# A decoder layer on one core: routing of a pair moved between the two minima, prologue reordered, biased rows moved on GpSimd

## The diff under test

On VectorE, `router_bias`, `router_max` and the first instruction of `route` now stand ahead of `cross_min(s, 1)`, the rest of `route` (now `route_key`) behind it; they stood behind the rotations. `norm_means(s - 1, 2)` follows `router_norm` at once. In the last steps this puts the routing ahead of expert tiles 0 to 3. On ScalarE `routing` moves from the end of the step to behind `cross_probs(s, 1)`, in step 16 to behind tile 1. On GpSimd `powers(s - 1, 2)` goes ahead of the scatter, and `with_bias(s)` ahead of `powers(s + 1, 1)`. In the prologue some loads, products and norms change places, the folded weights load through SyncE's queue, and VectorE makes the first rotated keys while GpSimd makes the queries.

```diff
@@ -279,6 +279,11 @@
                 tab[0:1, bass.ds(turn * TW, RING)], engines=(engine,), min_val=0, max_val=most,
                 skip_runtime_bounds_check_because="experts are clamped to E - 1, and a tile ends with its region at most")[1]
 
+        def rotated_part(eng, t, dst, done):
+            for c in range(HALF):
+                a = eng.tensor_tensor(dst[:, c].rearrange("p g t -> p (g t)"), t[:, 0, c], t[:, 1, 1 - c], ALU.add)
+            a.then_inc(done, 1)
+
         block = stack.enter_context(nc.Block())
 
 
@@ -306,8 +311,9 @@
             load_x(0, 0)
             sp.dma_start(cst[:, 0:K_COS], consts[:, 0:K_COS]).then_inc(l_ident, 16)
             sp.dma_start(wrt[:, :], w_router).then_inc(l_router, 16)
+            load_x(1, 1)
             sp.dma_start(cst[:, K_COS:], consts[:, K_COS:]).then_inc(l_cst, 16)
-            load_x(1, 1)
+            sp.dma_start(wfold[:, :, :, :].rearrange("p a c m -> p (a c m)"), w_fold).then_inc(l_fold, 16)
             sp.dma_start(wout[:, :, :].rearrange("p c m -> p (c m)"), w_out).then_inc(l_out, 16)
             sp.dma_start(bfold[:, :], b_fold).then_inc(l_bfold, 16)
             sp.dma_start(bout[:, :], b_out.to_broadcast([T, DX])).then_inc(l_bout, 16)
@@ -599,16 +605,16 @@
             pe.wait_ge(a_self, 1)
             first_product(0, 0)
             first_product(0, 1)
+            first_transposes(1)
             pe.wait_ge(a_vr, 1)
             first_v(0)
-            first_transposes(1)
             pe.wait_ge(l_fold, 16)
             fold_weights(0)
             first_scores(0)
             first_product(1, 0)
             first_product(1, 1)
+            first_probs_T(0)
             router_out()
-            first_probs_T(0)
             first_y(0)
             pe.wait_ge(a_fold, 1)
             pe.wait_ge(a_wor, 1)
@@ -627,7 +633,6 @@
         def _(act):
             act.dma_start(wself[:, :, :, :].rearrange("p a c m -> p (a c m)"), w_self).then_inc(l_self, 16)
             act.dma_start(wval[:, :, :].rearrange("p c m -> p (c m)"), w_value).then_inc(l_value, 16)
-            act.dma_start(wfold[:, :, :, :].rearrange("p a c m -> p (a c m)"), w_fold).then_inc(l_fold, 16)
             act.wait_ge(l_self, 16)
             act.activation(wself[:, 0], wself[:, 0], ACT.Copy, scale=-SCALE).then_inc(a_self, 1)
 
@@ -738,6 +743,8 @@
                         tile_norm(0, n)
                     for n in range(4):
                         tile(0, n)
+                        if n == 1:
+                            routing(s - 1)
                 if isinstance(s, int) and s == NP + 1:
                     tile(0, 6)
                 if live(s + 1):
@@ -750,6 +757,9 @@
                     evacuate(h1T[:, :, :, :], ps_T, pe_h1T, s + 3, pe_v, s + 2, a_h1T)
                 if live(s):
                     cross_probs(s, 1)
+                if live(s - 1) and not (isinstance(s, int) and s == NP):
+                    routing(s - 1)
+                if live(s):
                     for g in range(G):
                         evacuate(xpT[:, g], ps_xpT[g], pe_xpT, s * G + g + 1, pe_z, s * HALF, a_xpT)
                     evacuate(zT[:, 0], ps_z[0], pe_z, s * HALF + 1, pe_o, s, a_z)
@@ -761,16 +771,14 @@
                     values(s + 2, k)
                 if live(s + 1):
                     evacuate(h2T[:, :, :, :], ps_T, pe_h2T, s + 2, pe_qt, (s + 1) * HALF, a_h2T)
-                if live(s - 1):
-                    routing(s - 1)
                 if isinstance(s, int) and s == NP:
                     tile(0, 4)
                     tile(0, 5)
 
             norm(0, 0, 0, h1, lambda g: xs[:, 0, g, E:], a_h1, pe_h1T)
             evacuate(h1T[:, :, :, :], ps_T, pe_h1T, 1, pe_v, 0, a_h1T)
+            norm(1, 0, 1, h1, lambda g: xs[:, 1, g, E:], a_h1, pe_h1T)
             router_values()
-            norm(1, 0, 1, h1, lambda g: xs[:, 1, g, E:], a_h1, pe_h1T)
             values(0, 0)
             evacuate(h1T[:, :, :, :], ps_T, pe_h1T, 2, pe_v, 1, a_h1T)
             fold_queries()
@@ -901,8 +909,9 @@
                 wait(dve, a_er, p * G)
                 dve.tensor_tensor(dif[:, :, :], lg[:, :, :], mxr[:, :, :].to_broadcast([T, G, E]), ALU.subtract
                                   ).then_inc(d_dif, 1)
+
+            def route_key(p):
                 dve.wait_ge(d_dif, p + 1)
-
                 dve.scalar_tensor_tensor(out=key[:, :, :], in0=dif[:, :, :], scalar=0.0, in1=falling,
                                          op0=ALU.is_ge, op1=ALU.mult).then_inc(d_key, 1)
                 dve.wait_ge(d_key, p + 1)
@@ -1036,12 +1045,11 @@
 
                     cross_residual(s - 1, 1 - k, 16 + (half - 1 + k) * 16 * G)
                     router_norm(s - 1, 1 - k)
+                    norm_means(s - 1, 2)
                 if live(s + 2):
                     deviation(s + 2, k)
                 if live(s + 1):
                     first_min(s + 1)
-                if isinstance(s, int) and s == NP:
-                    norm_means(s - 1, 2)
                 if live(s - 2):
                     route_rows(s - 2, k)
                     route_row(s - 2, k)
@@ -1049,10 +1057,14 @@
                     cross_min(s, 0)
                 if live(s + 1):
                     first_sum(s + 1)
+                if live(s - 1):
+                    router_bias(s - 1, 1 - k)
+                    router_max(s - 1)
+                    route(s - 1)
                 if live(s):
                     cross_min(s, 1)
-                if live(s - 1) and not (isinstance(s, int) and s == NP):
-                    norm_means(s - 1, 2)
+                if live(s - 1):
+                    route_key(s - 1)
                 if live(s + 1):
                     first_residual(s + 1, 1 - k)
                 if live(s):
@@ -1071,10 +1083,6 @@
                     starts.extend(table(tab_b, 0, mybir.EngineType.DVE, (E - 1) * D))
                     for n in range(4):
                         tile(0, n, 16, starts)
-                if live(s - 1):
-                    router_bias(s - 1, 1 - k)
-                    router_max(s - 1)
-                    route(s - 1)
                 if live(s + 3):
                     first_norm(s + 3, 1 - k, (half + k) * 16 + 32)
                     norm_means(s + 3, 0)
@@ -1083,15 +1091,17 @@
 
             first_norm(0, 0, 16)
             norm_means(0, 0)
-            centred_router()
             dve.wait_ge(d_mv[0], 1)
             first_norm(1, 1, 16)
             norm_means(1, 0)
+            centred_router()
             own_constants()
             deviation(0, 0)
+            deviation(1, 1)
             rotate(0, 0)
             rotate(0, 1)
-            deviation(1, 1)
+            dve.wait_ge(d_tk, 1)
+            rotated_part(dve, tk, kr, g_k)
             first_min(0)
             rotate(1, 0)
             rotate(1, 1)
@@ -1145,10 +1155,7 @@
                 for t, dst, ready, done in ((tq, qr, d_tq, g_q), (tk, kr, d_tk, g_k)):
                     wait(pool, ready, p + 1)
                     wait(pool, pe_s, p)
-                    for c in range(HALF):
-                        a = pool.tensor_tensor(dst[:, c].rearrange("p g t -> p (g t)"), t[:, 0, c], t[:, 1, 1 - c],
-                                               ALU.add)
-                    a.then_inc(done, 1)
+                    rotated_part(pool, t, dst, done)
 
             def with_bias(p, slot):
                 wait(pool, d_x1, p + 1)
@@ -1191,19 +1198,17 @@
             def step(s, k, half):
                 if live(s + 2):
                     powers(s + 2, 0, k)
-                if isinstance(s, int) and s == NP:
+                if live(s - 1):
                     powers(s - 1, 2, 1 - k)
                 if live(s - 2):
 
                     scatter(s - 2, k, 16 + (half - 1) * 16 * G)
-                if live(s - 1) and not (isinstance(s, int) and s == NP):
-                    powers(s - 1, 2, 1 - k)
-                if live(s + 1):
-                    powers(s + 1, 1, 1 - k)
                 if live(s):
                     if isinstance(s, int) and s == 0:
                         pool.wait_ge(d_bvo, 1)
                     with_bias(s, k)
+                if live(s + 1):
+                    powers(s + 1, 1, 1 - k)
                 if live(s + 2):
                     rotated(s + 2)
                 if isinstance(s, int) and s == NP:
@@ -1213,7 +1218,8 @@
             powers(0, 0, 0)
             pool.wait_ge(g_rs[0], 1)
             powers(1, 0, 1)
-            rotated(0)
+            pool.wait_ge(d_tq, 1)
+            rotated_part(pool, tq, qr, g_q)
             padding_rows(0)
             padding_rows(1)
             rotated(1)
```

## The program it belongs to

```python
x = x + attn(layernorm(x))       # causal, one softmax over 256 channels, per-head q, k, v weights, rotary q and k
x = x + xattn(ctx, ctx, layernorm(x), Wk, Wv, bv, Wq, bq, Wo, bo)     # softmax over 375 context rows
logits = layernorm(x) @ router_w.T + router_b
idx, w = argmax(logits), softmax(logits)[idx]
x = x + w * (layernorm(x) @ expert_w[idx].T + expert_b[idx])
```

## The kernel as it stood

| | before |
|---|---|
| time, median of 3 runs | 342.91 us (342.32 to 343.01) |
| the profiled execution's own time | 340.42 us |
| its span in the trace | 338.6 us |
| TensorE busy | 301.7 us, 89% |
| VectorE busy | 241.8 us, 71% |
| ScalarE busy | 182.6 us, 54% |
| GpSimd busy | 199.3 us, 59% |
| mean granted clock of TensorE | 0.977 |
| TensorE busy from 30 to 282 us | 238.7 of 252.0 us |

### Profiler output for the unedited kernel

The page is one execution under the profiler, slowest core; times in us unless marked ns, Lnnn a source line. Parts: engine busy times, 40 slices in busy tenths (PEclk is TensorE's granted clock), DMA queues, the critical chain, the costliest instruction groups (busy, mean ns, idle before and its releaser), DMA issues.

```text
span 338.6 us, 7376 instructions
## 1 busy us (share of the span) xinstructions
PE 301.7 (89%) x1850; PEld 255.0 (75%) x1851; DVE 241.8 (71%) x802; ACT 182.6 (54%) x577; POOL 199.3 (59%) x383
## 2 busy tenths in 40 slices
PE   8898999999899989998998999999988876698960
PEld 8786989788787969796978888797967654476750
DVE  1453569797878788796978797987874656777770
ACT  2527565556656655655555556666554355366630
POOL 2641536575665848484757566584833644677772
PEclk9999999999999999999999999999999979799995
DMA  7663686151525333352615151533330054367620
GB/s 273 258 197 130 247 339 211 39 203 57 184 55 184 80 158 115 136 172 77 207 41 204 55 184 55 184 91 152 117 125 3 28 142 136 115 200 204 202 89 16
DMA packets 16279, 47.92 MB, mean 142 GB/s; under 512 B 2712, under 2 KB 11017, under 8 KB 13954
## 3 DMA queue, kind: packets, MB, share of 16 engines
q1 hardware_dynamic: 12322, 37.39, 32.8%
q0 software_dynamic: 3504, 8.96, 7.9%
q10 hardware_dynamic: 432, 1.33, 1.0%
HBM read 38.72 MB, written 9.38 MB: 142 GB/s over the span
## 4 chain that ended last, share of the span: by engine, by line
PE 56%; DVE 22%; issue 10%; DMA 4%; ACT 3%; POOL 2%; DVEq 1%; SPq 1%; POOLq 1%; ACTq 0%
PE bank L424 12%; PE bank L527 7%; PE bank L441 6%; PE bank L449 5%; PE bank L412 5%; DVE lg L888 4%; PE bank L356 4%; DVE st L796 3%; PE bank L392 3%; PE bank L378 3%; PE bank L368 2%; PE bank L347 2%; DMA xs<-in_x 2%; DVE x L854 2%; PE bank L431 2%
## 5 line engine op out<-in xcount | busy, mean ns | idle before, releaser
L1171 POOL DMA_INDIRECT routed_rows<-rowx,pos x32 | 32.0, 999 | 48.9 <-DVE pos L931 40.5
L424 PE MATMUL bank<-cx,qt 128*112 128x375 f32 x128 | 44.0, 486 | 6.6 <-DVE rowx L877 4.5
L441 PE MATMUL bank<-xpT,cx 128*128 128x112 f32 x384 | 45.4, 275 | 0.8 <-DVE x L854 0.8
L441 PEld LDWEIGHTS bank<-xpT,cx 128*128 128x128 f32 x384 | 45.2, 192 | 1.1 <-DVE x L854 1.0
L1136 POOL TENSOR_SCALAR ve<-mv 112x2 f32<-112x2 f32 x48 | 11.1, 231 | 57.3 <-DVE mv L804 56.2
L527 PE MATMUL bank<-wexp,ehT 128*128 x140 | 39.1, 406 | 4.0 <-ACT ehT L682 4.0
L1186 POOL DMA_INDIRECT out<-eo,eid x35 | 34.7, 990 | 13.2 <-issue 7.8
L424 PEld LDWEIGHTS bank<-cx,qt 128*112 128x112 f32 x128 | 21.3, 176 | 22.0 <-issue 8.6
L888 DVE SCALAR_TENSOR_TENSOR lg<-rowx,wrt 112x8 f32<-112x8 f32 x32 | 32.8, 1065 | 0.0
L449 PE MATMUL bank<-wvo,zT 128*112 128x264 f32 x128 | 31.2, 387 | 0.4 <-ACT zT L645 0.4
L638 ACT ACTIVATE h<-xs,nm,rs 112x256 f32<-112x256 f32 x32 | 17.5, 592 | 25.5 <-POOL nm L1141 25.5
(11 more groups left out here) (146 smaller groups left out, 718.6 us busy)
## 6 DMA issues: line engine op xcount, KB each, us to landing
cx<-in_ctxs SPq DMA_DIRECT2D x16, 1518.0 KB, 6.3
er_rows<-routed_rows SPq DMA_DIRECT2D x35, 130.0 KB, 2.5
xs<-in_x SPq DMA_DIRECT2D x16, 224.0 KB, 2.7
wexp<-in_w_expert SPq DMA_DIRECT2D x1, 2048.0 KB, 9.1
routed_rows<-padt POOLq DMA_DIRECT2D x2, 520.0 KB, 5.9
bexp<-in_b_expert SPq DMA_DIRECT2D x1, 1024.0 KB, 11.0
wfold<-in_w_fold ACTq DMA_DIRECT2D x1, 768.0 KB, 6.1
out<-eo,eid POOLq DMA_INDIRECT x35, 2.7
```

What stands on the lines that cost most here:

```text
L424: m = pe.matmul(ps_xs[g], qt[:, c, g], cx[:, slot, g, NAT + c * S:NAT + (c + 1) * S], start=(c == 1), stop=(c == 0))
L441: m = pe.matmul(ps_z[c][:, g], cx[:, slot, g, n * D + c * P:n * D + (c + 1) * P], xpT[:, g, n], start=(n == 0), stop=(n == ST - 1))
L1171: pool.indirect_dma_start(out=scratch, out_offset=bass.IndirectOffsetOnAxis(ap=pos[:, slot, g:g + 1].bitcast(U32), axis=0), in_=row[:, slo ...
```

## Forecast, written ahead of the run

The prediction took TensorE to bound the steady steps, its matmuls back to back except for waits on the cross residual. Steady steps 5.5 + tail 2.5 + prologue 0.5 = 8.5 us off 342.9 us, about 334.4 us, range 330.5 to 339.

## Measured

New time over old: 0.9507, so faster.

| | before | after |
|---|---|---|
| time, median | 342.62 us (4 runs, the three above and one more; 341.67 to 343.01) | 325.45 us (4 runs, 324.96 to 326.44) |
| ratio, 95% interval | | 0.9507, 0.9476 to 0.9537 |
| the profiled execution's own time | 340.42 us | 326.44 us |
| its span | 338.6 us | 324.6 us |
| TensorE busy | 301.7 us, 89% | 297.0 us, 91% |

The kernel became 17.2 us faster by the medians and 14.0 us by the two traces. Of the 3.2 us between the two, 2.2 us are the profile of before, which was faster than its median, and 1.0 us that of after, which was slower than its median.

A forecast was written before the change was run, and what follows sets the result against it.

The forecast's parts named there:

- the term of the steady steps: TensorE's waits for the cross residual before cross scores should go, as it ends some 3 us earlier: 5.5 us, at most 6.6.
- The room in front of the second minimum: On VectorE: logits take 0.36 us there, maximum and difference under 1 us; ScalarE takes up the minimum 0.7 us after it.
- The way to slower: GpSimd stretches the moved logits too, second minimum ends 3 us later, 1.5 us lost per step: about 355 us; slower: 0.08.
- The tail: Last pair's routing comes before four expert tiles on VectorE, cutting TensorE's 3.0 us wait: 2.5 us counted.
- The prologue: Start of the kernel, where TensorE hardly waits: 0.5 us counted.

## Looking back

### Why the prediction was right in its direction and wrong in its size

The prediction was 334.4 us, 330.5 to 339; measured were 325.45 us. The mechanism was right: 8.5 us were forecast and 17.2 us came by the medians, 14.0 us by the two traces. The step that failed is the term of the steady steps, those from the second to the last pair's cross scores: it took the waits that the profile lists for all that a late residual costs, and so put the term at 5.5 us, at most 6.6; it measured 12.9 us.

**The main cause.** The routing of a pair left VectorE's stretch between the rotations and the cross residual, where it took 4.0 us a step. The residual then came before TensorE needed it for its next cross scores, and the steady steps fell from 15.2 to 16.2 us to 14.62 us, 12.9 us over 14 steps. That this stretch is the cause is shown: with nine idle reductions of 4.13 us put where the routing had stood, and everything else as changed, the kernel took 346.87 us, 1.6% more than the kernel before, and 6.3 us of waits stood ahead of the cross scores again. Most of the 4.0 us was no work of the routing's own but its meeting with GpSimd: with only the biased rows moved out of its way, the routing took 1.5 us in its old place and the waits ahead of the cross scores went too. But TensorE then waited 12.5 us for normalised rows, as GpSimd made their powers behind the biased rows, and the kernel took 343.88 us. Of the other parts, the order of the biased rows is worth nothing that shows once the routing has moved (326.6 us with it undone), and the prologue is worth 2.1 us in the trace by the start of the first cross scores (329.1 us with it undone; 2.5 us more than the run with the biased rows undone, timed beside it).

**Steady steps, forecast 5.5 us, measured 12.9 us.** The list of waits held 6.6 us ahead of the cross scores. But only 6.9 us of the 12.9 us were idle time; 6.0 us were counted as busy. Two things were missed. A stop costs more than its idle time: from the last scores to the cross scores the steps lost 8.6 us, not 6.6 us, since the idle time counts from the modelled end of a matmul, and matmuls that follow without a stop start some 0.17 us ahead of that end. And 4.6 us more were lost from the start of the cross scores to the projections, in rows that show no wait. About 1.0 us of them is the stop again: behind one, the eight cross scores took 2.77 us, without one 2.69 us. Another 2.9 us lie in the seven steps whose first minimum started 1.0 us or more behind the cross scores; this is the row minimum of the self-attention, which VectorE does behind the residual and which the same late residual made late. Delaying it alone in the changed kernel, to 1.05 us behind the start of the cross scores, gave 4.77 us from there to the projections, against 4.81 us in steps of before and 4.38 us after. The other steps of before lost 0.27 us there with the minimum 0.71 us late. Beyond the 0.08 us of the stop that part stays open, and it is not the first minimum's: 0.87 us late in every second step of that run, it cost 0.03 us. The Trainium skill, Perfetto Trace Analysis, section Identifying the Most-Contended Engine, says that matmul busy time is no good measure of how close TensorE is to its limit; the trace agrees: 208.05 against 202.04 us busy for the same matmuls at a granted clock of 1.00. The page's reason, that pipelined instructions look smaller in a trace, is not what is seen here, where waiting made the busy time larger.

**The room in front of the second minimum: right.** The forecast had the routing pass between the two minima of the cross scores without delaying ScalarE, since its logits would take some 0.36 us there. The logits take 0.34 us there, not 2.44 us, and the second minimum ends 3.37 us behind the cross scores' start, 3.35 us before. The way to slower that it named, logits stretched by GpSimd in the new place too, did not come about.

**The tail, forecast 2.5 us, measured nothing** (77.12 and 77.11 us from the last pair's cross scores to the end). The forecast was that the last pair's routing, moved ahead of the first expert tiles on VectorE, would save most of a wait of 3.0 us of TensorE. That did happen. The last pair's logits, at 281.65 us behind four tiles before, now stand ahead of them:

```profile
262.23 0.36 DVE L896 SCALAR_TENSOR_TENSOR lg<-rowx,wrt 112x8 f32<-112x8 f32 x2 [1.28 <-POOL rowx L1151]
```

and the matmuls of that pair's ranks (the places of its rows within their experts) start 10.0 us behind the first tile's transposes, not 12.8 us. But 1.2 us were lost ahead of those transposes. By the second minimum, which waits behind the logits, 0.3 us had gone (it starts 3.1 us behind the last pair's cross scores, 2.8 us before). Then a scatter and the biased rows on GpSimd, which now follow it at once, met VectorE's small tables for the expert tiles, whose first three rows took 0.16, 0.15 and 0.15 us before. After:

```profile
253.23 1.46 POOL L1164 TENSOR_TENSOR x1b<-x,bvo 112x264 f32<-112x264 f32 x2
```

```profile
252.76 0.62 DVE L961 TENSOR_TENSOR_SCAN cum<-cst,til 1x8 f32<-1x8 f32 x1
253.41 0.66 DVE L995 SCALAR_TENSOR_TENSOR w<-cum,cst 1x8 f32<-1x8 f32 x1
254.11 0.61 DVE L997 SCALAR_TENSOR_TENSOR w<-til,w 1x8 f32<-1x8 f32 x1
```

The other 1.5 us were lost in the later tiles, and the new order need not cost them: from the first tile's transposes to the end it was 65.5 us before and 64.2 us here, but 62.2 to 63.4 us in the traces of the three experiments on the changed kernel that change nothing in the tail. Their tails took 75.0 to 76.6 us in all, so the new order is worth between nothing and 2 us, and the trace of after stands at the low end.

**The prologue, forecast 0.5 us, measured 1.1 us** between the starts of the first cross scores (30.14 and 29.05 us). The term was too small by more than that: over all traces the old prologue reached this point at 30.14 to 31.59 us and the new one at 28.83 to 29.05 us, 2.0 us apart in the mean. What moved is the second pair's transposes on TensorE, which waited 0.5 us for the norm in the kernel before, 1.7 us when the old prologue was put back, and no longer wait. This and the tail may be some of the 3.2 us by which the medians moved further than the two traces.

### What to carry to other kernels

When an engine that feeds TensorE is late, price the move by the step's length from one fixed instruction to the next and by what the whole pipeline takes with no wait, not by the sum of the listed waits: here the list held half (6.6 of 12.9 us). Look for a late engine's further work (here the first minimum behind the residual) and count its delay as well. Compare one trace with several: the prologue looked worth 1.1 us by two traces and 2.0 us by eight. Before small VectorE work is moved or rewritten, see what GpSimd does beside it: the 8-element logits cost 0.34 us in one place and 2.44 us in another.

### What the runs showed of the hardware

An instruction of VectorE can be held up by several GpSimd instructions in a row. In the kernel before, the second logits instruction (112x8, about 0.2 us when alone) took 2.02 us, from 132.66 to 134.68 us, across the second biased row and both rotated queries on GpSimd:

```profile
132.66 2.02 DVE L888 SCALAR_TENSOR_TENSOR lg<-rowx,wrt 112x8 f32<-112x8 f32 x1
132.68 0.75 POOL L1157 TENSOR_TENSOR x1b<-x,bvo 112x264 f32<-112x264 f32 x1
133.37 1.29 POOL L1149 TENSOR_TENSOR qr<-tq 128x224 f32<-128x224 f32 x2
```

A product with a scalar per partition (one tensor operand) in its place was held up just as long, 2.46 us for two, while nine reductions (one tensor operand), the first of them beside the rotated rows, ran at 0.46 us each. Nor did every GpSimd instruction hold the logits up: with the biased rows moved alone they took 0.36 us from 147.55 us on, beside a power of 112x2 on GpSimd that took 0.71 us from 147.49 us on. The Trainium skill, SBUF — State Buffer, section Who interferes with whom, says that VectorE and GpSimd share a pair of ports, that a VectorE instruction with two SBUF inputs contends for it with a GpSimd instruction that reads SBUF, that `tensor_scalar` can when it runs in a two-port mode, and that `tensor_reduce` on trn2 never does. The logits at 2.02 us and the reductions at 0.46 us agree, and so does the product at 2.46 us for two, if it ran in such a mode, which no run shows. That the hold goes on over GpSimd instructions that start later is what the runs add.
